# Subtracting the low halves of the second layer's expert weights on VectorE instead of GpSimd

**Profile.** The page is one execution under the profiler, slowest core; times in us unless marked ns, Lnnn a source line. Parts: engine busy times, 40 slices in busy tenths (PEclk is TensorE's granted clock), DMA queues, the critical chain, the costliest instruction groups (busy, mean ns, idle before and its releaser), DMA issues.

```text
span 1323.4 us, 25477 instructions
## 1 busy us (share of the span) xinstructions
PE 1184.0 (89%) x8118; PEld 1099.4 (83%) x8119; DVE 874.8 (66%) x1819; ACT 545.9 (41%) x995; POOL 414.8 (31%) x416
## 2 busy tenths in 40 slices
PE   6999999999999999999993468889879897799992
PEld 5897998989889889898883368789779897799992
DVE  4675477854668537684357968866885868966651
ACT  2432445434344334543333245535544545444431
POOL 0010003400024000240003365665664566644540
PEclk9999999999999999999995688899889899999997
DMA  4000001100001000000001314525433536323337
GB/s 155 1 33 0 1 1 33 64 1 0 2 33 64 0 1 1 33 33 0 1 1 64 135 68 129 154 44 148 146 82 59 168 94 179 96 53 59 56 48 258
DMA packets 66205, 82.69 MB, mean 62 GB/s; under 512 B 11104, under 2 KB 56544, under 8 KB 66144
## 3 DMA queue, kind: packets, MB, share of 16 engines
q1 hardware_dynamic: 52128, 63.48, 14.7%
q0 software_dynamic: 14016, 18.37, 7.7%
HBM read 60.85 MB, written 22.02 MB: 63 GB/s over the span
## 4 chain that ended last, share of the span: by engine, by line
PE 79%; DVE 13%; ACT 2%; issue 2%; DMA 2%; SPq 1%; POOL 1%; ACTq 0%; POOLq 0%; DVEq 0%
PE ps L1567 71%; DVE hs L1535 7%; PE ps L1647 2%; PE ps L1857 1%; PE ps L1609 1%; PE ps L1580 1%; ACT h L971 1%; DVE hs L1537 1%; DVE one_hot L1122 1%; DMA rows<-acc_rows 1%; ACT w2s L931 1%; DVE pick_hi L1130 1%; PE ps L1600 1%; PE ps L1656 1%; PE ps L1669 1%
## 5 line engine op out<-in xcount | busy, mean ns | idle before, releaser
L1567 PE MATMUL ps<-w2s,hs 128*128 128x256 f32 x1728 | 265.6, 291 | 46.9 <-DVE hs L1537 46.5
L1567 PEld LDWEIGHTS ps<-w2s,hs 128*128 128x128 f32 x1728 | 235.9, 198 | 52.3 <-DVE hs L1537 50.0
L1567 PE MATMUL ps<-xt,w1s 128*128 128x256 f32 x1746 | 269.0, 292 | 3.2 <-issue 1.7
L1567 PEld LDWEIGHTS ps<-xt,w1s 128*128 128x128 f32 x1746 | 237.5, 198 | 5.0 <-issue 2.9
L1535 DVE CAST hs<-h 128x256 fp32r<-128x256 f32 x288 | 178.5, 620 | 87.7 <-ACT h L971 45.8
L971 ACT ACTIVATE h<-ps,b1t 128x256 f32<-128x256 f32 x288 | 136.8, 475 | 121.1 <-PE ps L1567 100.9
L707 POOL DMA_INDIRECT acc_rows<-y_w,now_s x72 | 117.6, 1633 | 170.1 <-issue 163.3
L1537 DVE TENSOR_TENSOR hs<-h,hs 128x256 fp32r<-128x256 f32 x288 | 124.2, 431 | 9.9
L589 POOL TENSOR_TENSOR tl_r<-tl_eps,minus_half 128x4 f32<-128x4 f32 x16 | 16.2, 1013 | 350.8 <-DVE tl_eps L1243 350.8
L1567 PE MATMUL ps<-xs,wh 128*128 128x512 f32 x384 | 123.1, 401 | 1.5 <-issue 1.5
L694 POOL DMA_INDIRECT xg<-xf_rows,now_g x76 | 86.8, 1143 | 48.1 <-POOL now_g L690 35.5
(11 more groups left out here) (213 smaller groups left out, 1908.5 us busy)
## 6 DMA issues: line engine op xcount, KB each, us to landing
w1r<-in_w SPq DMA_DIRECT2D x16, 1024.0 KB, 5.0
w2r<-in_w SPq DMA_DIRECT2D x16, 1024.0 KB, 8.9
b2t<-in_b SPq DMA_DIRECT2D x36, 128.0 KB
xn<-in_x SPq DMA_DIRECT2D x4, 1024.0 KB, 4.9
acc_rows<-r_out SPq DMA_DIRECT2D x4, 1024.0 KB, 4.5
xf_rows<-xf SPq DMA_DIRECT2D x4, 1024.0 KB, 5.0
rows<-acc_rows SPq DMA_DIRECT2D x8, 512.0 KB, 7.4
out_tokens<-cols_out SPq DMA_DIRECT2D x8, 512.0 KB, 9.2
```

Of the source, the lines that this page charges most:

```text
L1567: ins = t.matmul(out, left[l], right[r], start=first and n == 0, stop=last and n == 2, **more)
```

**Starting point.**

| | before |
|---|---|
| median of three runs | 1328.66 us |
| span of the profiled execution | 1323.4 us |
| TensorE busy (matmul) | 1184.0 us, 89% |
| VectorE busy | 874.8 us, 66% |
| ScalarE busy | 545.9 us, 41% |
| GpSimd busy | 414.8 us, 31% |
| subtractions of GpSimd, L729 | x64, 88.3 us, mean 1774 ns |
| casts of `hs` on VectorE, L1535 | x288, 178.5 us, mean 620 ns |

**Task.**

```python
probs = jax.nn.softmax(logits, axis=-1)
dispatch_w, expert_idx = jax.lax.top_k(probs, TOP_K)
combine = jnp.sum(jax.nn.one_hot(expert_idx, E, dtype=xf.dtype) * dispatch_w[..., None], axis=1)
out = jnp.zeros_like(xf)
for e in range(E):
    h = jax.nn.gelu(xf @ w1[e] + b1[e], approximate=False)   # 256 -> 1024
    y = h @ w2[e] + b2[e]                                    # 1024 -> 256
    out = out + combine[:, e:e + 1] * y
return x + out.reshape(B, S, D)
```

**Patch.** The four pieces move from GpSimd's program to VectorE's. VectorE's pieces of a splitting step are now eight: one behind each of the chunks 0, 1, 3, 4, 5 and 6 and two behind chunk 7. The first expert's four join the four that VectorE makes while the routing tables are built. The semaphore of GpSimd goes, and its waits become waits for VectorE's.

```diff
-            def split_w2(s, n, u):
-                pool.wait_ge(w2_in[n], at(u, 16, 16))
-                if not (isinstance(s, int) and s < 2):
-                    pool.wait_ge(y_mm, at(s, FC, -FC))
-                for f in range(4, 8):
-                    pool.wait_ge(ws_act, at(s, 8, f + 1))
-                    c = slice((2 * (f - 4)) * C, (2 * (f - 4) + 2) * C)
-                    g.tensor_tensor(w2s[n][1][:, :, :].rearrange("p f c -> p (f c)")[:, c], w2r[:, n, c],
-                                    w2s[n][0][:, :, :].rearrange("p f c -> p (f c)")[:, c].bitcast(F32),
-                                    ALU.subtract).then_inc(ws_pool, 1)
...
-            W_AT = (0, 1, 3, 4)
+            W_AT = {0: (0,), 1: (1,), 3: (2,), 4: (3,), 5: (4,), 6: (5,), 7: (6, 7)}
...
+                if f == 4:
+                    dve.wait_ge(w2_in[n], at(u, 16, 16))
+                    if not first:
+                        dve.wait_ge(y_mm, at(s, FC, -FC))
                 dve.wait_ge(ws_act, at(s, 8, f + 1))
-                c = slice(f * 512, (f + 1) * 512)
...
+                c = slice(f % 4 * 512, (f % 4 + 1) * 512)
+                raw_w = (w1r, w2r)[f // 4]
+                hi, lo = [a[:, :, :].rearrange("p a b -> p (a b)") for a in (w1s, w2s)[f // 4][n]]
+                v.tensor_tensor(lo[:, c], raw_w[:, n, c], hi[:, c].bitcast(F32), ALU.subtract).then_inc(ws_dve, 1)
 
             def first_pieces():
-                for f in range(4):
+                for f in range(8):
                     w_piece(0, 0, 0, f)
...
-                    if split and f in W_AT:
-                        w_piece(s + 1, 1 - n, (i if n == 0 else i + 1), W_AT.index(f))
+                    if split:
+                        for piece in W_AT.get(f, ()):
+                            w_piece(s + 1, 1 - n, (i if n == 0 else i + 1), piece)
...
-                    pe.wait_ge(ws_dve, at(s, 4, 4))
+                    pe.wait_ge(ws_dve, at(s, 8, 4))
...
-                    pe.wait_ge(ws_act, at(s, 8, 5 + f // 2))
-                    pe.wait_ge(ws_pool, at(s, 4, 1 + f // 2))
+                    pe.wait_ge(ws_dve, at(s, 8, 5 + f // 2))
```

More of the change, by code:

```diff
@@ L362, in hybrid_block_kernel @@
         ws_dve = signal("ws_dve")
-        ws_pool = signal("ws_pool")
         g_in = [signal(f"g_in{n}") for n in range(2)]
@@ L503, in expert_load @@
                     sp.sem_inc(sp_held, 1)
-                    sp.wait_ge(ws_dve, at(s, 4, -4))
-                    sp.sem_inc(sp_held, 1)
-                    sp.wait_ge(ws_pool, at(s, 4, -4))
+                    sp.wait_ge(ws_dve, at(s, 8, -8))
                     sp.sem_inc(sp_held, 1)
@@ L709, in scatter @@
                         bounds_check=TOK - 1, oob_is_err=False, compute_op=ALU.add).then_inc(added, 16)
[L711 to L720, removed]
-            def split_w2(s, n, u):
-                pool.wait_ge(w2_in[n], at(u, 16, 16))
-                if not (isinstance(s, int) and s < 2):
-                    pool.wait_ge(y_mm, at(s, FC, -FC))
-                for f in range(4, 8):
-                    pool.wait_ge(ws_act, at(s, 8, f + 1))
-                    c = slice((2 * (f - 4)) * C, (2 * (f - 4) + 2) * C)
-                    g.tensor_tensor(w2s[n][1][:, :, :].rearrange("p f c -> p (f c)")[:, c], w2r[:, n, c],
-                                    w2s[n][0][:, :, :].rearrange("p f c -> p (f c)")[:, c].bitcast(F32),
-                                    ALU.subtract).then_inc(ws_pool, 1)
             gather(0, 0, True)
             gather(1, 1, True)
-            lo_pieces(0, 0, 0)
             def steps(i, first):
@@ L742, in steps @@
                         scatter(s - 1, 1 - n, first)
-                    lo_pieces(s + 1, 1 - n, (i if n == 0 else i + 1))
             steps(0, True)
@@ L1484, in w_piece @@
                         dve.wait_ge(h_mm, at(s, FC, -FC))
+                if f == 4:
+                    dve.wait_ge(w2_in[n], at(u, 16, 16))
+                    if not first:
+                        dve.wait_ge(y_mm, at(s, FC, -FC))
                 dve.wait_ge(ws_act, at(s, 8, f + 1))
-                c = slice(f * 512, (f + 1) * 512)
-                v.tensor_tensor(w1s[n][1][:, :, :].rearrange("p k f -> p (k f)")[:, c], w1r[:, n, c],
-                                w1s[n][0][:, :, :].rearrange("p k f -> p (k f)")[:, c].bitcast(F32),
-                                ALU.subtract).then_inc(ws_dve, 1)
+                c = slice(f % 4 * 512, (f % 4 + 1) * 512)
+                raw_w = (w1r, w2r)[f // 4]
+                hi, lo = [a[:, :, :].rearrange("p a b -> p (a b)") for a in (w1s, w2s)[f // 4][n]]
+                v.tensor_tensor(lo[:, c], raw_w[:, n, c], hi[:, c].bitcast(F32), ALU.subtract).then_inc(ws_dve, 1)
             def first_pieces():
-                for f in range(4):
+                for f in range(8):
                     w_piece(0, 0, 0, f)
@@ L1522, in steps @@
                         with dve.Else():
-                            dve.wait_ge(ws_dve, at(s, 4, 4))
-                            dve.sem_inc(ws_dve, 4)
+                            dve.wait_ge(ws_dve, at(s, 8, 8))
+                            dve.sem_inc(ws_dve, 8)
                             chunks(i, n, first, False)
```

**Predicted.** VectorE was to pace splitting steps narrowly, TensorE the others. 15 x (17.0 - 12.5) = 68 us gained, less 2.4 us at the start, leaves about 66 us: 1328.66 - 66 = 1263 us; predicted 1262 us, from 1244 to 1284.

**Outcome.** Change in run time: -5.4%.

The changed kernel takes 1253.34 us (median of four runs, 1250.58 to 1257.57), against 1325.97 us for the kernel before in the same comparison. The ratio is 0.9457, with a 95% interval from 0.9425 to 0.9489: 72.6 us faster.

The account below looks back on a forecast made before the run.

Parts of the forecast that it names:

- the hold plus a while at half pace behind it: Splitting steps before: TensorE idles 3.46 us behind the held cast; matmuls at half pace make up the rest of 5.5 us.
- the pace, narrowly: Splitting steps after: with eight subtractions, 0.61 us apart, VectorE needs 12.0 us against TensorE's 11.50 us.
- 0.5 us more: Splitting steps after: casts meeting GpSimd's gathers and scatters, and the double piece at a step's end, add some 0.5 us.
- The step without splitting: Steps that split nothing: TensorE paces them at 11.50 us, all of it busy, with VectorE busy 7.13 us.
- VectorE's overhang: Splitting steps after: VectorE needs 12.0 us against TensorE's 11.50 us, and with some 0.5 us added the step takes 12.5 us.
- the first expert's four subtractions: Ahead of the routing tables: four more VectorE subtractions cost 2.4 us by the same spacing.
- The slower end: Splitting steps: VectorE delays TensorE each chunk, clock at half pace; about 19 us a step, near 1359 us; slower, chance 0.02.

**Why the prediction was right, and where its terms were off.**

**The main cause.** The kernel became 72.6 us faster because GpSimd's subtractions no longer hold VectorE. In 14 of the 15 steps that split new weights, four of them ran back to back for 5.5 us, and a VectorE cast ended only with the last of them, 5.57 to 6.36 us after it began where it takes 0.29 us undisturbed; TensorE stood for up to 3.5 us waiting for its result. (The first of the 15 differs and is told below.) The proof is the needless work: with four subtractions added back to GpSimd, on data that nobody reads, the changed kernel went from 1253.3 to 1351.8 us, with a held instruction of 6.45 us and a TensorE wait of 4.77 us in one step. The results of GpSimd had not been late for anyone: before the change TensorE waited 46.5 us for `hs` in the expert steps, and none of its listed waits was for the second layer's low halves.

**Removed: the held time.** The prediction read a splitting step as 17.0 us; from turn to turn the mean is 17.09 us. It took the loss to be the hold plus a while at half pace behind it. That stood: in the step that it read, six matmuls took 1.65 us shortly after the wait, against 0.87 us in an undisturbed step, with a granted clock of 0.58 from the end of the wait, at 931.67 us, to 936.50 us. Over whole steps the granted clock was 0.81 to 0.90 before, the first splitting step excepted, and 1.00 in all 15 after. Summed over the 15 steps before, TensorE idled 48.6 us and was busy 31.5 us longer than 15 x 11.75 us: of the 5.3 us lost in a step, some 3.2 us are waits and 2.1 us slower matmuls. The two levels of TensorE's clock are 1.2 and 2.4 GHz; matmuls at twice their usual time are the lower one.

**Added: four subtractions on VectorE.** The prediction had VectorE become the pace, narrowly: eight subtractions would bring its work to 12.0 us against TensorE's 11.50 us, and 0.5 us more were added for 12.5 us a step. That the added work lengthens the steps was right; that it paces them was not, and the size was off: the mean step takes 12.08 us. Two numbers were mis-sized. The step without splitting was read as 11.50 us from a window that was no period; from turn to turn it is 11.75 us. And VectorE's overhang was put at 1.0 us, of which 0.33 us came, and not in every step. Eight of the 15 took 11.76 to 11.83 us, hardly more than TensorE's own pace, with VectorE busy 11.19 to 11.49 us in them. The other seven took 12.01 to 12.95 us, and VectorE was not full in them either (10.34 to 11.70 us). They are just those in which the kernel's loop, two steps a pass, begins a new pass. In six of them VectorE, through with the double piece (the two subtractions behind a step's last chunk), idled for 0.96 to 1.11 us before the first cast of the pass, and TensorE then waited 0.33 to 0.68 us for that chunk; no other wait of TensorE for `hs` is left. One of the six:

```profile
908.27 1.29 DVE L1466 TENSOR_TENSOR w2s<-w2r,w2s 128x512 fp32r<-128x512 f32 x2
...
910.52 0.29 DVE L1512 CAST hs<-h 128x256 fp32r<-128x256 f32 x1 [0.96 <-PE ps L1545]
...
911.55 0.97 PE L1545 MATMUL ps<-w2s,hs 128*128 128x256 f32 x6 [0.33 <-DVE hs L1514]
```

So VectorE is late at one place of a pass rather than too slow for the step; what keeps it idle there the runs do not show. With the four subtractions left out altogether the splitting steps fell to 11.75 us and the kernel to 1248.8 us, so 15 x 0.33 = 5 us is all that VectorE charges for them. Of the two causes at hand for this third of a microsecond, the weights' load by itself falls: ScalarE waited for it about as long without the subtractions (9.0 against 10.8 us).

**The start.** For the first expert's four subtractions, which now lie ahead of the routing tables, the prediction had 2.4 us. From VectorE's first piece to the last table it is 6.64 us after and 4.51 us before, so they cost 2.1 us. But the first turn is 4.9 us later, although this execution came 0.8 us earlier to the first piece. The missing term is 3.5 us: the first reload of weights waits until the first expert's raw weights are split, which GpSimd used to finish only after the first gathers; with all of it done by VectorE ahead of the tables, the reload starts at 775.9 us instead of 787.9 us, beside the first gather, and the gather takes 8.1 us from issue to turn instead of 4.6 us. With the reload held back it took 4.6 us again.

**The sum.** 15 x 4.5 = 68 us less 2.4 us were forecast, 15 x 5.0 = 75 us less 4.9 us came: 66 against 70 us in the profiled spans and 72.6 us in the medians. The measured 1253.3 us lies inside the forecast range of 1244 to 1284 us, 9 us below the 1262 us named. The steps gave 7 us more than forecast and the start took 2.5 us more; that these errors worked against each other was luck.

**The slower end did not come.** It needed TensorE at half pace through every splitting step, starved a little in each chunk. In all 15 splitting steps after the change the granted clock was 1.00, and all of TensorE's waits for `hs` came to 2.7 us, the longest 0.7 us.

**Sum of the holds, or the length of one?** Spread over the chunks, the same needless subtractions cost 61 us instead of 98 us, with 69.5 us of extra VectorE time instead of 89.4 us. Most of the price is the held time itself, wherever it stands; the unbroken block adds TensorE waits of up to 4.9 us (2.8 us when spread), and the granted clock over the whole span was 0.939 against 0.962. In the block's run TensorE waited 68.6 us for `hs` and was busy 29.8 us longer than in the changed kernel for the same matmuls; in the spread one it was 43.2 and 17.4 us. How much of the waits is due to the length of the block alone was not separated.

The kernel before has a case of its own. In its first splitting step small gaps, 0.4 us in all, parted GpSimd's four subtractions, and four VectorE instructions were held one after another instead of one for the whole time:

```profile
790.96 5.93 POOL L729 TENSOR_TENSOR w2s<-w2r,w2s 128x512 fp32r<-128x512 f32 x4 [1.06 <-ACT w2s L931]
791.25 1.38 DVE L1535 CAST hs<-h 128x256 fp32r<-128x256 f32 x1
...
792.67 1.39 DVE L1537 TENSOR_TENSOR hs<-h,hs 128x256 fp32r<-128x256 f32 x1
...
793.98 1.77 DVE L1487 TENSOR_TENSOR w1s<-w1r,w1s 128x512 fp32r<-128x512 f32 x1
...
795.67 1.36 DVE L1535 CAST hs<-h 128x256 fp32r<-128x256 f32 x1
```

That step took 14.79 us at a granted clock of 1.00; the other 14 took 16.8 to 17.7 us at 0.81 to 0.90.

The Trainium skill says the same of the cause: in "SBUF — State Buffer", section "Who interferes with whom", a VectorE instruction in a two-port mode (casts can be) contends with GpSimd, one with two SBUF inputs with a GpSimd instruction that reads SBUF, and the one that comes second is blocked, not slowed. The traces agree that both kinds are held: a cast for 6.35 us, and a subtraction with both inputs in SBUF for 6.45 us. On which came second they are plain in three steps of the kernel before, as here:

```profile
943.60 5.54 POOL L729 TENSOR_TENSOR w2s<-w2r,w2s 128x512 fp32r<-128x512 f32 x4
943.70 5.61 DVE L1535 CAST hs<-h 128x256 fp32r<-128x256 f32 x1 [0.58 <-ACT h L971]
```

In eleven others the held cast had begun 0.65 to 0.67 us before the first subtraction, beside a scatter of GpSimd. The same section says that a VectorE instruction with at most one SBUF input outside such modes does not contend. In the trace before, the subtraction that reads PSUM and SBUF began inside a GpSimd block and took its usual 0.69 us:

```profile
781.34 4.98 POOL L729 TENSOR_TENSOR w2s<-w2r,w2s 128x512 fp32r<-128x512 f32 x4
781.59 0.69 DVE L1499 TENSOR_TENSOR xt<-ps,xt 128x512 fp32r<-128x512 f32 x1 [7.70 <-ACT xt L935]
```

**What to carry to other kernels.**

Before work is left on GpSimd because VectorE looks fuller, compare mean and median of VectorE's instructions in the same stretch: casts of 620 ns in the mean and 293 ns in the median were the sign here, and 88 us of GpSimd work was costing about that much of VectorE. The busy share of an engine counts what it is held for; VectorE took 64 more instructions and became 53 us less busy. When work that frees a buffer is finished earlier, look for the transfers that it was holding back and for what they will meet.

**What the runs showed of the hardware that was not expected.**

A hold can span several GpSimd instructions: four subtractions back to back, 1.38 us each, kept one VectorE instruction for 5.6 to 6.5 us, and VectorE got nothing done between them; with gaps of 0.4 us in all, four instructions were held for 1.36 to 1.77 us each. Where the pieces were made to wait for chunks, the holds were shorter: the longest cast and the longest subtraction of `hs` were 2.21 and 2.82 us with the spaced needless work, and 4.59 and 4.02 us with the spaced pieces of the old kernel. The hold can also begin ahead of the subtractions: the cast of 6.35 us began 0.67 us before them, while GpSimd was issuing a scatter. Casts that met a scatter alone took up to 0.59 us in place of 0.29 us.

Two weight loads of 1 MB each, issued just ahead of the first gather, delayed its landing by 3.5 us.
